# Causal masks of an attention kernel: GpSimd selects for the exponentials and the first query block, mask matmuls for the second

## The chip, the cores and the metric

One core of one Trainium2 chip. The time is the device time of one execution in microseconds (us); several runs are given by their median.

## The reference, cut to what matters

Input: four sequences of 256 tokens with 512 features, 32 heads of 16. All in float32.

```python
xn = layernorm(x)
q, k, v = split(xn @ qkv_w + qkv_b)          # 32 heads of 16, rope on q and k
scores = einsum('bqhd,bkhd->bhqk', q, k) / 4
scores = scores + (1 - tril(ones)) * -66504.0
probs = softmax(scores)
s = einsum('bhqk,bkhd->bqhd', probs, v).reshape(b, s, e) @ out_w + out_b
# LoRA experts: router logits, top 2 of 4, softmax gates
g = silu(sum over experts of gate * (xn @ A.T) @ B.T * 4)
out = x + s * g
```

## The kernel before

The four sequences (batches, b) follow one another, interleaved. Within a batch the 32 heads are taken in eight groups of four, U = 8 b + u; two groups make a pair s. Tokens are in two blocks of 128 (t = 0, 1). What an engine does in which order is written out by hand: `plan` sorts all steps by a tick, and every engine goes through the one list `ORDER` and does its own part of each step. `ATTENTION` gives the ticks of a pair's steps (100 ticks from pair to pair, so 400 to a batch), `ROW`, `FIRST`, `SECOND` and `LAST` those of a batch. An engine that waits in one step holds up all its later steps. The engines meet by counting semaphores only.

The steps of a group, with their lines:

- **row** (n = 3 U + i): scores with queries on the partitions, to find each query's maximum. i = 0 is query block 0 of all four heads (128 keys each), i = 1 and 2 are block 1 of two heads each (256 keys). TensorE first writes the causal mask into the bank's diagonal blocks with one matmul of tri_row by mask_id, a scaled identity (L767), and adds the scores to it (L771). Two PSUM banks (`row_bank`) take turns; row n waits until the maximum of n - 2 was taken (L762). VectorE takes the maximum (L623).
- **msplit, mt**: for a pair, VectorE splits the negated maxima into three bf16 parts (L632 to L635), TensorE transposes them (L779), ScalarE copies them to m_rows (L480) and issues a DMA from its queue into three rows of the stacked operands (L485).
- **tt** (n = 3 U + i): scores with keys on the partitions, the maximum already subtracted through those three rows. i = 0 and 1 are key block 0 of two heads each against all 256 queries, i = 2 is key block 1 of four heads against query block 1. Again a mask matmul first (tri_col, L796), then the scores (L800), in two banks (`t_bank`). ScalarE takes the exponential into `probs` (L497), which has six buffers.
- **pv, ov**: TensorE multiplies the exponentials by v and a column of ones, which gives the row sums (L823); it waits for the third exponential of its group (L808). ScalarE copies the result to o_t (L508).

Around it lie, for each batch, the layer norm (ln_stats, ln_apply, with small GpSimd operations L405, L406), transposes (xt), projections in float32 by three passes (proj, L712 to L719), rope on VectorE (L594, L596) with its last addition on GpSimd (L417), transposes of q and k and their split into bf16 parts (qkt; L611, L614, L615 on VectorE), the stacking DMAs (L359), the gates and experts, and the output (otok, ctxt, wo), whose last addition GpSimd does (L424). At the start ScalarE and GpSimd (or VectorE) also split the weights into a high and a low part (L438, L412; the last two pieces, wo_hi and wo_lo, are the output weights, which lie in the space of `probs` until then).

```python
ATTENTION = {
    ("row", 0): -10, ("row", 1): -4, ("row", 2): 17, ("row", 3): 32, ("row", 4): 40, ("row", 5): 58,
    ("msplit",): 63, ("mt",): 89, ("tt", 0): 123, ("tt", 1): 134, ("tt", 2): 140, ("tt", 3): 165,
    ("pv", 0): 171, ("ov", 0): 174, ("tt", 4): 174, ("tt", 5): 174, ("pv", 1): 204, ("ov", 1): 206,
}
```

Of the kernel before, what the change touches and what calls it, by code (L numbers as in the profile page):

```python
# [39 lines left out]
    ("msplit",): 63, ("mt",): 89, ("tt", 0): 123, ("tt", 1): 134, ("tt", 2): 140, ("tt", 3): 165,  # L40
# [45 lines left out]
def plan(NB, NU):  # L86
# [8 lines left out]
    for s in range(NB * NG):  # L95
        for name, tick in ATTENTION.items():
            kind, i = name[0], name[1:]
            if kind in ("row", "tt"):
# [25 lines left out]
def bass_attention_times_silu_lora(nc, x, w_all, bias, w_out, experts_b, rope, out):  # L124
# [15 lines left out]
    MID = (H - VCUT) * D  # L140
    MASK_ID = 163.0
# [17 lines left out]
    with ExitStack() as ctx:  # L159
# [45 lines left out]
        tri_col = sb("tri_col", [P, P], BF16)  # L205
# [4 lines left out]
        neg_half = sb("neg_half", [P, NT, 1])  # L210
        mx = sb("mx", [P, 2, NT, 8])
# [60 lines left out]
        row_full, row_max = sem("row_full"), sem("row_max")  # L272
        mp_ready = sem("mp_ready")
        m_in = [sem("m_in0"), sem("m_in1")]
        t_full, exp_done = sem("t_full"), sem("exp_done")
# [94 lines left out]
        def _(pool):  # L370
# [23 lines left out]
            masked(tri_col, MASK_TRI, ALU.is_gt, 1, -1).then_inc(masks_ready, 1)  # L394
# [4 lines left out]
            for step in ORDER:  # L399
# [26 lines left out]

        @block.scalar
        def _(act):
            act.dma_start(bias_raw, bias.rearrange("o (p j) -> (o p) j", p=P)).then_inc(bias_in, 16)
            for step in ORDER:  # L430
# [42 lines left out]
                if kind == "mt":  # L473
# [11 lines left out]
                    act.dma_start(stack[96:99, 0, 8 * g:8 * g + 8, :], m_rows[:, s % 2, :]).then_inc(m_in[s % 2], 16)  # L485
                if kind == "tt":
# [48 lines left out]
        def _(dve):  # L535
# [18 lines left out]
            for step in ORDER:  # L554
# [61 lines left out]
                if kind == "row":  # L616
# [5 lines left out]
                    dve.wait_ge(row_full, n_ + 1)  # L622
                    dve.tensor_reduce(m[:, t, h0:h1], row_bank[n_ % 2][:, :].rearrange("p (h n) -> p h n", h=h1 - h0),  # L623
# [84 lines left out]
        def _(pe):  # L708
# [14 lines left out]
            for step in ORDER:  # L723
# [28 lines left out]
                if kind == "row":  # L752
# [5 lines left out]
                    if n == 0:  # L758
                        pe.wait_ge(masks_ready, 4)
                    if n >= 2:  # L760

                        pe.wait_ge(row_max, n - 1)  # L762
# [4 lines left out]
                    pe.matmul(bank[:, :, t * P:(t + 1) * P], tri_row[:, :],  # L767
                              mask_id[:, :].unsqueeze(1).broadcast_to([P, len(heads), P]), start=True, stop=False,
                              skip_group_check=True)
                    for j, h in enumerate(heads):  # L770
                        last = pe.matmul(bank[:, j, :], stack[0:96, 0, 4 * u + h, t * P:(t + 1) * P],  # L771
                                         stack[0:96, 1, 4 * u + h, 0:width], start=False, stop=True,
# [9 lines left out]
                if kind == "tt":  # L782
# [7 lines left out]
                    if n >= 2:  # L790
# [5 lines left out]
                    pe.matmul(bank[:, :, 0:P], tri_col[:, :],  # L796
                              mask_id[:, :].unsqueeze(1).broadcast_to([P, len(heads), P]), start=True, stop=False,
                              skip_group_check=True)
                    for j, h in enumerate(heads):
                        last = pe.matmul(bank[:, j, :], stack[0:99, 1, 4 * u + h, kb * P:(kb + 1) * P],  # L800
                                         stack[0:99, 0, 4 * u + h, q0:S], start=False, stop=True,
                                         skip_group_check=True)
                    last.then_inc(t_full, 1)
                if kind == "pv":
# [3 lines left out]
                    pe.wait_ge(exp_done, 3 * U + 3)  # L808
# [94 lines left out]
```

## Time and profile before

| | |
|---|---|
| median of 3 runs | 272.05 us (270.95 to 274.22) |
| the profiled execution, its own time | 271.67 us |
| its span, first to last instruction | 269.9 us |
| TensorE busy (matmuls) | 242.4 us, 90% of the span |
| TensorE weight loads (overlap matmuls) | 179.6 us, 67% |
| VectorE busy | 186.1 us, 69% |
| ScalarE busy | 110.8 us, 41% |
| GpSimd busy | 53.1 us, 20% |
| mean granted TensorE clock | 0.977 |

In the rows, PE is TensorE, PEld its weight loads, DVE VectorE, ACT ScalarE, POOL GpSimd. `128x512 f32<-128x512 f32` is output from input in partitions x elements. A row in order of time begins with its start and its length in us; `[1.93 <-DVE m_parts L635]` is idle time of the engine before it and what ended it. Matmuls overlap one another, so the length of one is more than the distance to the next. Shares of busy time are means over stretches with different limits; the stretches have to be read one by one.

### The profile page before, as it was taken

The page shows a single profiled execution, that of the slowest core. Times are in us where ns is not written, and L with a number is a line of the kernel's source. Part 1 is how long each engine was busy: PE and PEld are TensorE (multiplying, and loading weights), DVE is VectorE, ACT ScalarE, POOL GpSimd, SP SyncE. Part 2 cuts the span into 40 slices and gives each one's busy share as a digit, 9 for nine tenths or more (in the row PEclk, how much of TensorE's full clock was granted, in tenths as well). Part 3 has the DMA queues.
Part 4 walks back from the last instruction along what each step waited for, and adds up shares of the span by engine and source line. Part 5 has one row for each costly group of instructions (what it writes and reads, how often), then busy time and mean ns, then how long its engine had stood idle before and what let it go on. Part 6 is the DMA issues. An engine that isn't in the chain of part 4 may idle for free.

```text
span 269.9 us, 5523 instructions
## 1 busy us (share of the span) xinstructions
PE 242.4 (90%) x1984; PEld 179.6 (67%) x1984; DVE 186.1 (69%) x426; ACT 110.8 (41%) x230; POOL 53.1 (20%) x66
## 2 busy tenths in 40 slices
PE   0698889979968789999999999999999989999993
PEld 0586777757644467778768687687777746766572
DVE  4867975673696974679959666599866578954361
ACT  3522341014643550355544343064736255644720
POOL 7264513613000111320001213110010100010103
PEclk9999799988998999999999999999999999999998
DMA  6992036665105465600332655300515665000001
GB/s 236 326 344 96 5 59 101 104 104 89 23 8 95 74 104 93 102 8 1 65 58 43 132 94 112 59 0 14 87 26 117 103 132 88 4 32 14 39 0 78
DMA packets 15144, 22.03 MB, mean 82 GB/s; under 512 B 4366, under 2 KB 4750, under 8 KB 15118
## 3 DMA queue, kind: packets, MB, share of 16 engines
q1 hardware_dynamic: 14542, 21.49, 37.4%
q8 instruction: 16, 0.26, 0.4%
q10 hardware_dynamic: 576, 0.21, 0.3%
q14 instruction: 10, 0.08, 0.1%
HBM read 6.73 MB, written 2.10 MB: 33 GB/s over the span
## 4 chain that ended last, share of the span: by engine, by line
PE 77%; DVE 8%; POOL 4%; DMA 4%; issue 3%; ACT 3%; POOLq 0%; ACTq 0%; DVEq 0%
PE misc_bank L712 12%; PE misc_bank L713 11%; PE misc_bank L714 11%; PE o_bank L823 8%; PE t_bank L800 7%; PE row_bank L771 6%; PE t_bank L796 5%; PE row_bank L767 5%; DMA stack<-m_rows 4%; PE misc_bank L719 3%; PE misc_bank L832 2%; PE misc_bank L749 1%; PE misc_bank L839 1%; DVE mx L623 1%; PE misc_bank L779 1%
## 5 line engine op out<-in xcount | busy, mean ns | idle before, releaser
L623 DVE TENSOR_REDUCE mx<-row_bank 128x2 f32<-128x512 f32 (+1 forms) x96 | 64.2, 684 | 23.3 <-PE row_bank L771 23.0
L497 ACT ACTIVATE probs<-t_bank 128x512 f32<-128x512 f32 x96 | 55.1, 597 | 32.4 <-PE t_bank L800 29.1
L712 PE MATMUL misc_bank<-w_hi,x_hi 128*128 128x512 f32 (+2 forms) x128 | 49.1, 383 | 1.4 <-DVE x_lo L582 1.0
L713 PE MATMUL misc_bank<-w_lo,x_hi 128*128 128x512 f32 (+2 forms) x128 | 45.6, 356 | 0.0
L714 PE MATMUL misc_bank<-w_hi,x_lo 128*128 128x512 f32 (+2 forms) x128 | 45.4, 355 | 0.0
L800 PE MATMUL t_bank<-stack 99*128 99x256 bf16 (+1 forms) x256 | 37.4, 247 | 0.0
L771 PE MATMUL row_bank<-stack 96*128 96x128 bf16 (+1 forms) x256 | 37.0, 249 | 0.0
L796 PE MATMUL t_bank<-mask_id,tri_col 128*128 128x256 bf16 (+1 forms) x96 | 30.1, 314 | 4.0 <-DMA stack<-m_rows 3.7
L767 PE MATMUL row_bank<-mask_id,tri_row 128*128 128x256 bf16 (+1 forms) x96 | 30.5, 317 | 2.2 <-DVE mx L623 2.2
L424 POOL TENSOR_TENSOR fin<-fin,xs 128x512 f32<-128x512 f32 x8 | 10.2, 1273 | 107.2 <-DVE fin L704 107.2
L417 POOL TENSOR_TENSOR qk_rot<-qk_rot,rope_sin_part 128x512 f32<-128x512 f32 x16 | 20.5, 1281 | 49.1 <-DVE rope_sin_part L596 49.1
L712 PEld LDWEIGHTS misc_bank<-w_hi,x_hi 128*128 128x128 f32 x128 | 25.6, 200 | 4.8 <-issue 1.2
L823 PE MATMUL o_bank<-probs,v_ones 128*17 128x128 f32 (+1 forms) x512 | 27.5, 334 | 0.0
L714 PEld LDWEIGHTS misc_bank<-w_hi,x_lo 128*128 128x128 f32 x128 | 25.2, 197 | 3.0
L508 ACT ACTIVATE o_t<-o_bank 128x256 f32<-128x256 f32 x32 | 12.3, 384 | 35.8 <-PE o_bank L823 35.8
L713 PEld LDWEIGHTS misc_bank<-w_lo,x_hi 128*128 128x128 f32 x128 | 25.4, 198 | 2.3
L800 PEld LDWEIGHTS t_bank<-stack 99*128 99x128 bf16 x256 | 22.6, 98 | 5.4
L771 PEld LDWEIGHTS row_bank<-stack 96*128 96x128 bf16 x256 | 22.7, 99 | 5.1
L594 DVE TENSOR_TENSOR qk_rot<-misc_bank,rope_t 128x512 f32<-128x512 f32 x16 | 11.1, 691 | 19.2 <-PE misc_bank L719 19.0
L823 PEld LDWEIGHTS o_bank<-probs,v_ones 128*17 128x17 f32 x512 | 11.9, 98 | 14.7 <-issue 6.8
L480 ACT ACTIVATE m_rows<-misc_bank 24x256 bf16<-24x256 bf16 x16 | 5.9, 367 | 28.1 <-PE misc_bank L779 28.1
L767 PEld LDWEIGHTS row_bank<-mask_id,tri_row 128*128 128x128 bf16 x96 | 9.3, 96 | 11.7 <-issue 9.4
(108 smaller groups left out, 350.4 us busy)
## 6 DMA issues: line engine op xcount, KB each, us to landing
stack<-parts SPq DMA_DIRECT2D x192, 64.0 KB, 2.4
stack<-in_w_all SPq DMA_DIRECT2D x4, 512.0 KB, 4.4
out<-fin SPq DMA_DIRECT2D x8, 256.0 KB, 2.3
xs<-in_x SPq DMA_DIRECT2D x3, 512.0 KB, 10.5
stack<-in_w_all SPq DMA_DIRECT2D x2, 580.0 KB, 6.8
probs<-in_w_out SPq DMA_DIRECT2D x2, 512.0 KB, 9.4
xs<-in_x SPq DMA_DIRECT2D x2, 256.0 KB, 3.0
ctx_n<-in_experts_b SPq DMA_DIRECT2D x2, 128.0 KB, 9.6
```

Source lines behind the costliest of these rows:

```text
L417: pool.tensor_tensor(qk_rot[:, t, w, :], qk_rot[:, t, w, :], rope_sin_part[:, r % 2, :], ALU.add).then_inc(rope_done, 1)
L497: nc.scalar.activation(probs[:, n % 6, :], t_bank[n % 2][:, :], ACT.Exp, scale=SCALE).then_inc(exp_done, 1)
L508: nc.scalar.activation(o_t[:, u, :], o_bank[:, 0:S], ACT.Copy).then_inc(o_copied, 1)
L623: dve.tensor_reduce(m[:, t, h0:h1], row_bank[n_ % 2][:, :].rearrange("p (h n) -> p h n", h=h1 - h0), AX.X, ALU.max).then_inc(row_max, 1)
L712: pe.matmul(bank, hi, rhs_hi, start=(k == 0), stop=False)
L713: pe.matmul(bank, hi, rhs_lo, start=False, stop=False)
L714: last = pe.matmul(bank, lo, rhs_hi, start=False, stop=False)
L767: pe.matmul(bank[:, :, t * P:(t + 1) * P], tri_row[:, :], mask_id[:, :].unsqueeze(1).broadcast_to([P, len(heads), P]), start=True, stop=False,
L771: last = pe.matmul(bank[:, j, :], stack[0:96, 0, 4 * u + h, t * P:(t + 1) * P], stack[0:96, 1, 4 * u + h, 0:width], start=False, stop=True ...
L796: pe.matmul(bank[:, :, 0:P], tri_col[:, :], mask_id[:, :].unsqueeze(1).broadcast_to([P, len(heads), P]), start=True, stop=False, skip_grou ...
L800: last = pe.matmul(bank[:, j, :], stack[0:99, 1, 4 * u + h, kb * P:(kb + 1) * P], stack[0:99, 0, 4 * u + h, q0:S], start=False, stop=True, ...
L823: last = pe.matmul(o_bank[32 * h:32 * h + D + 1, kb * P:S], v_ones[:, b % 2, kb, 8 * h + u, :], probs[:, n % 6, at:at + width], start=(kb ...
```

## The change

The tt steps lose their mask matmul, and so do the row steps with i = 0; the rows of block 1 keep theirs. Instead GpSimd sets the exponentials of masked pairs to zero in place (`affine_select`, on the first 128 columns of each head; for 2 or 4 heads), and pv waits for that (`causal_done`). For row i = 0, ScalarE copies the bank into a new SBUF tile `scores` of two buffers (rcopy), GpSimd writes the mask value over the masked pairs in it (rmask), and VectorE takes the maximum from there. The bank is free for the next row once the copy is done. The maxima get ticks of their own (rmax), later than their rows; msplit goes from 63 to 67, mt from 89 to 92. tri_col is not built any more. On TensorE the order of the steps stays but for ten rows that go one or two places ahead and six mt that go behind their next steps.

```diff
     ("row", 0): -10, ("row", 1): -4, ("row", 2): 17, ("row", 3): 32, ("row", 4): 40, ("row", 5): 58,
-    ("msplit",): 63, ("mt",): 89, ("tt", 0): 123, ("tt", 1): 134, ("tt", 2): 140, ("tt", 3): 165,
+    ("rcopy", 0): -8, ("rcopy", 3): 35, ("rmask", 0): -7, ("rmask", 3): 36, ("rmax", 0): 3, ("rmax", 1): 4,
+    ("rmax", 2): 22, ("rmax", 3): 44, ("rmax", 4): 47, ("rmax", 5): 63,
+    ("msplit",): 67, ("mt",): 92, ("tt", 0): 123, ("tt", 1): 134, ("tt", 2): 140, ("tt", 3): 165,
...
+    NSC = 2
...
+        scores = sb("scores", [P, NSC, 512])
...
             masked(tri_row, MASK_TRI, ALU.is_gt, -1, 1).then_inc(masks_ready, 1)
-            masked(tri_col, MASK_TRI, ALU.is_gt, 1, -1).then_inc(masks_ready, 1)
...
+                if kind == "rmask":
+
+                    U = step[1] // 3
+                    own = scores[:, U % NSC, :].rearrange("p (h n) -> p h n", h=4)
+                    pool.wait_ge(row_copied, U + 1)
+                    pool.affine_select(out=own, in_=own, compare_op=ALU.is_ge, fill=MASK / SCALE, base=0,
+                                       pattern=[[0, 4], [-1, P]], channel_multiplier=1).then_inc(row_masked, 1)
+                if kind == "tt":
+
+                    N = step[1]
+                    heads = 4 if N % 3 == 2 else 2
+                    own = probs[:, N % 6, :].rearrange("p (h n) -> p h n", h=heads)[:, :, 0:P]
+                    pool.wait_ge(exp_done, N + 1)
+                    pool.affine_select(out=own, in_=own, compare_op=ALU.is_ge, fill=0.0, base=0,
+                                       pattern=[[0, heads], [1, P]], channel_multiplier=-1).then_inc(causal_done, 1)
...
+                if kind == "rcopy":
+                    n = step[1]
+                    U = n // 3
+                    act.wait_ge(row_full, n + 1)
+                    if U >= NSC:
+                        act.wait_ge(row_max, 3 * (U - NSC) + 1)
+                    nc.scalar.activation(scores[:, U % NSC, :], row_bank[n % 2][:, :], ACT.Copy).then_inc(row_copied, 1)
...
-                if kind == "row":
+                if kind == "rmax":
...
-                    dve.wait_ge(row_full, n_ + 1)
-                    dve.tensor_reduce(m[:, t, h0:h1], row_bank[n_ % 2][:, :].rearrange("p (h n) -> p h n", h=h1 - h0),
+                    if i == 0:
+                        dve.wait_ge(row_masked, U + 1)
+                    else:
+                        dve.wait_ge(row_full, n_ + 1)
+                    source = scores[:, U % NSC, :] if i == 0 else row_bank[n_ % 2][:, :]
+                    dve.tensor_reduce(m[:, t, h0:h1], source.rearrange("p (h n) -> p h n", h=h1 - h0),
...
-                        pe.wait_ge(row_max, n - 1)
+                        if n % 3 == 2:
+                            pe.wait_ge(row_copied, (n - 2) // 3 + 1)
+                        else:
+                            pe.wait_ge(row_max, n - 1)
...
-                    pe.matmul(bank[:, :, t * P:(t + 1) * P], tri_row[:, :],
-                              mask_id[:, :].unsqueeze(1).broadcast_to([P, len(heads), P]), start=True, stop=False,
-                              skip_group_check=True)
+                    if i:
+                        pe.matmul(bank[:, :, t * P:(t + 1) * P], tri_row[:, :],
+                                  mask_id[:, :].unsqueeze(1).broadcast_to([P, len(heads), P]), start=True, stop=False,
+                                  skip_group_check=True)
...
-                    pe.matmul(bank[:, :, 0:P], tri_col[:, :],
-                              mask_id[:, :].unsqueeze(1).broadcast_to([P, len(heads), P]), start=True, stop=False,
-                              skip_group_check=True)
...
-                    pe.wait_ge(exp_done, 3 * U + 3)
+                    pe.wait_ge(causal_done, 3 * U + 3)
```

## Rows read from the trace of the kernel before

**Rows 1.** Busy time by stretch: us, PE, PEld, DVE, ACT, POOL (instructions), PE clock, DMA.

```profile
40.00:60.00 20.00, 17.96 (x100) 13.63 (x101) 13.25 (x22) 1.61 (x3) 7.95 (x5) 0.98 0.62 103
...
98.00:156.00 58.00, 58.00 (x499) 43.85 (x498) 42.60 (x102) 25.00 (x55) 8.83 (x10) 1.00 0.37 65
...
156.00:214.00 58.00, 58.00 (x499) 43.72 (x498) 41.68 (x99) 25.11 (x56) 7.80 (x7) 1.00 0.36 66
...
214.00:240.00 26.00, 24.80 (x255) 16.75 (x256) 20.06 (x60) 14.73 (x31) 0.38 (x1) 1.00 0.35 66
...
240.00:256.00 16.00, 15.77 (x162) 10.71 (x165) 7.43 (x19) 9.91 (x21) 2.54 (x2) 1.00 0.09 35
```

**Rows 2.** The chain that ended last, whole span: share by line (the line ends there).

```profile
by line: PE misc_bank L712 11.5%; PE misc_bank L713 10.8%; PE misc_bank L714 10.8%; PE o_bank L823 8.0%; PE t_bank L800 6.8%; PE row_bank L771 6.5%; PE t_bank L796 5.4%; PE row_bank L767 5.1%; DMA stack<-m_rows 3.9%; issue 2.8%; PE misc_ban
```

**Rows 3.** TensorE in order of time: start us, us, line, output and inputs, count.

```profile
100.02 0.38 PE L796 MATMUL t_bank<-mask_id,tri_col 128*128 128x512 bf16 x1
...
100.23 0.39 PE L800 MATMUL t_bank<-stack 99*128 99x128 bf16 x4
...
107.18 0.27 PE L796 MATMUL t_bank<-mask_id,tri_col 128*128 128x256 bf16 x1
...
107.29 0.38 PE L800 MATMUL t_bank<-stack 99*128 99x256 bf16 x2
```

**Rows 4.** Groups by line: shapes, count, busy us, mean ns, idle before.

```profile
L497 ACT ACTIVATE probs<-t_bank 128x512 f32<-128x512 f32 x96 | 55.1, 597 | 32.4 <-PE t_bank L800 29.1 <-POOL wo_lo L412 2.3
...
L382 POOL TENSOR_SCALAR_AFFINE_SELECT ident<-ident 128x128 f32<-128x128 f32 x1 | 0.3, 294 | 0.1
...
L381 POOL MEMSET ident<- 128x128 f32 x1 | 0.2, 205 | 0.1
...
L387 POOL MEMSET pick_rows<- 128x512 f32 x1 | 0.5, 527 | 0.0
```

**Rows 5.** Column masks (L796) by stretch, 214 to 256 us: PE and PEld busy.

```profile
214.00:240.00 26.00, 5.33 (x17) 1.64 (x17) 1.00 0.35 66
...
240.00:256.00 16.00, 3.72 (x12) 1.15 (x12) 1.00 0.09 35
```

**Rows 6.** VectorE and GpSimd in order of time, 22 to 32 us.

```profile
22.99 0.43 DVE L614 CAST parts<-part_rest 128x512 bf16<-128x512 f32 x1
...
27.50 1.00 DVE L614 CAST parts<-part_rest 128x512 bf16<-128x512 f32 x1
...
28.53 3.04 DVE L615 TENSOR_TENSOR parts<-part_rest,parts 128x512 bf16<-128x512 f32 x1
...
26.94 1.27 POOL L417 TENSOR_TENSOR qk_rot<-qk_rot,rope_sin_part 128x512 f32<-128x512 f32 x1 [0.25 <-DVE rope_sin_part L596]
...
28.17 2.85 POOL L412 TENSOR_TENSOR w_lo<-stack,w_hi 128x1160 fp32r<-128x1160 f32 x1
```

**Rows 7.** GpSimd, VectorE, TensorE and the m_rows transfer, 46 to 62 us.

```profile
46.02 2.86 POOL L412 TENSOR_TENSOR wo_lo<-probs,wo_hi 128x1024 fp32r<-128x1024 f32 x1
...
50.62 0.69 DVE L594 TENSOR_TENSOR qk_rot<-misc_bank,rope_t 128x512 f32<-128x512 f32 x1 [0.23 <-POOL qk_rot L417]
...
55.80 1.26 POOL L417 TENSOR_TENSOR qk_rot<-qk_rot,rope_sin_part 128x512 f32<-128x512 f32 x1 [2.52 <-DVE rope_sin_part L596]
...
56.35 0.74 DVE L632 TENSOR_SCALAR m_parts<-mx 128x16 bf16<-128x16 f32 x1
...
57.86 0.27 PE L779 MATMUL misc_bank<-ident_b,m_parts 128*24 128x128 bf16 x2 [1.93 <-DVE m_parts L635]
...
58.57 2.79 DMA stack<-m_rows
...
61.29 2.37 POOL L412 TENSOR_TENSOR wo_lo<-probs,wo_hi 128x1024 fp32r<-128x1024 f32 x1 [4.23 <-ACT wo_hi L438]
```

**Rows 8.** The chain that ended last, 253 to 257 us: start, us, what.

```profile
253.01 0.78 PE o_bank L823 x16
...
254.44 0.23 PE t_bank L800 x4
...
255.66 0.77 PE o_bank L823 x16
```

More of the change, by code:

```diff
@@ L97, in plan @@
             kind, i = name[0], name[1:]
-            if kind in ("row", "tt"):
+            if kind in ("row", "rcopy", "rmask", "rmax", "tt"):
                 step = (kind, 6 * s + i[0])
@@ L204, in bass_attention_times_silu_lora @@
         tri_row = sb("tri_row", [P, P], BF16)
-        tri_col = sb("tri_col", [P, P], BF16)
         ln_st = sb("ln_st", [P, NT, 6])
@@ L271, in bass_attention_times_silu_lora @@
         stack_in = [sem(f"stack_in{u}") for u in range(NU)]
-        row_full, row_max = sem("row_full"), sem("row_max")
+        row_full, row_copied, row_masked = sem("row_full"), sem("row_copied"), sem("row_masked")
+        row_max = sem("row_max")
         mp_ready = sem("mp_ready")
         m_in = [sem("m_in0"), sem("m_in1")]
-        t_full, exp_done = sem("t_full"), sem("exp_done")
+        t_full, exp_done, causal_done = sem("t_full"), sem("exp_done"), sem("causal_done")
         o_full, o_copied = sem("o_full"), sem("o_copied")
@@ L758, in _ @@
                     if n == 0:
-                        pe.wait_ge(masks_ready, 4)
+                        pe.wait_ge(masks_ready, 3)
                     if n >= 2:
-                        pe.wait_ge(row_max, n - 1)
+                        if n % 3 == 2:
+                            pe.wait_ge(row_copied, (n - 2) // 3 + 1)
+                        else:
+                            pe.wait_ge(row_max, n - 1)
                     heads = range(4) if i == 0 else range(2 * i - 2, 2 * i)
@@ L766, in _ @@
                     width = 512 // len(heads)
-                    pe.matmul(bank[:, :, t * P:(t + 1) * P], tri_row[:, :],
-                              mask_id[:, :].unsqueeze(1).broadcast_to([P, len(heads), P]), start=True, stop=False,
-                              skip_group_check=True)
+                    if i:
+                        pe.matmul(bank[:, :, t * P:(t + 1) * P], tri_row[:, :],
+                                  mask_id[:, :].unsqueeze(1).broadcast_to([P, len(heads), P]), start=True, stop=False,
+                                  skip_group_check=True)
                     for j, h in enumerate(heads):
                         last = pe.matmul(bank[:, j, :], stack[0:96, 0, 4 * u + h, t * P:(t + 1) * P],
-                                         stack[0:96, 1, 4 * u + h, 0:width], start=False, stop=True,
+                                         stack[0:96, 1, 4 * u + h, 0:width], start=(i == 0 and j == 0), stop=True,
                                          skip_group_check=True)
@@ L795, in _ @@
                     bank = t_bank[n % 2][:, :].rearrange("p (h n) -> p h n", h=len(heads))
-                    pe.matmul(bank[:, :, 0:P], tri_col[:, :],
-                              mask_id[:, :].unsqueeze(1).broadcast_to([P, len(heads), P]), start=True, stop=False,
-                              skip_group_check=True)
                     for j, h in enumerate(heads):
                         last = pe.matmul(bank[:, j, :], stack[0:99, 1, 4 * u + h, kb * P:(kb + 1) * P],
-                                         stack[0:99, 0, 4 * u + h, q0:S], start=False, stop=True,
+                                         stack[0:99, 0, 4 * u + h, q0:S], start=(j == 0), stop=True,
                                          skip_group_check=True)
```

## The prediction

> **What bounds the kernel now.** I read the busy times stretch by stretch first [rows 1]. From 98 to 214 us TensorE is busy 58.00 of 58 us in each of two equal stretches, at a granted clock of 1.00 (2.4 GHz): two whole batches of eight head groups, where nothing but the length of TensorE's own queue counts. VectorE is at 42.60 of 58 there, ScalarE at 25.00, GpSimd at 8.83. From 214 us on the same holds nearly (24.80 of 26, 15.77 of 16). Before 98 us it doesn't: in 40 to 60 us TensorE is busy 17.96 of 20 and waits for others. Second, the chain that ended last [rows 2]: the column masks (L796) hold 5.4% of the 269.9 us span, 14.6 us, the row masks (L767) 5.1%, 13.8 us. Matmuls overlap, so what a mask is worth is not its duration but the distance between starts [rows 3]: 100.02 to 100.23 for a 512-column mask, 0.21 us; 107.18 to 107.29 for a 256-column one, 0.11 us.
>
> **What goes.** A head group has three tt steps with masks of 256, 256 and 512 columns, and one row step (i = 0) with a 512-column mask. All four go: 0.11 + 0.11 + 0.21 + 0.21 = 0.64 us of TensorE queue per group, 20.5 us over 32 groups. The weight loads that go with them overlap matmuls and count nothing. The building of tri_col goes too; it sits on GpSimd before the first data and is covered by them.
>
> **What comes, per group.** ScalarE copies one row bank, 128x512 from PSUM: the exponential of the same shape takes 0.597 us [rows 4], so 8 x 0.6 = 4.8 us per batch on top of 25.00 of 58. Not a bound. GpSimd gets four selects: two of 128x256, two of 128x512 elements (the row scores and the third tt). The only select on record is 128x128 in 0.294 us [rows 4]. Memsets of 128 and 512 elements take 0.205 and 0.527, so about 0.10 us is fixed; a select is then 0.10 + 0.194 per 128 elements: 0.49 us for 256, 0.88 us for 512. Bounds: with the memset's slope only (0.322 more for 384 elements) 0.62 for 512 and 0.40 for 256; with nothing fixed 1.18 and 0.59. I take the middle values, since the select's row is the only one of its kind. A group costs 2 x 0.49 + 2 x 0.88 = 2.74 us (2.04 to 3.54), a batch 21.9, with the old 8.83 30.7 us of the 52.9 that would be left of 58.00 - 8 x 0.64. GpSimd is no bound at either end (25.2 to 37.2). VectorE's maximum of a first block now reads SBUF instead of PSUM; I leave it at the same price.
>
> **What is dearer than it looks.** GpSimd and VectorE stand in each other's way. The cast L614 takes 0.43 us at 22.99, but 1.00 at 27.50, while GpSimd's addition runs from 26.94 to 28.21; the subtraction L615 that starts at 28.53 takes 3.04 us and ends half a microsecond after GpSimd's at 31.02 [rows 6]. L632, on 16 elements a partition, takes 0.74 us and ends with the addition that began at 55.80 [rows 7]. So I count VectorE instructions that work from SBUF alone as held until the GpSimd instruction in flight is done. By the code a batch has about 40: 16 of msplit, 8 of qkt, 2 of ln_apply, 14 of the gates. With GpSimd in flight 30.7 / 52.9 = 58% of the time, and 0.4 us left on average (half of 0.49 to 1.28), that is 40 x 0.58 x 0.4 = 9.3 us: VectorE goes from 42.6 to 51.9 us in a stretch of 52.9. (The Trainium skill, SBUF — State Buffer, section "Who interferes with whom", states it as a rule: the shared pair of ports is an exclusive lock that whoever is first holds for its whole instruction; it names casts and tensor_scalar in two-port modes and tensor_tensor with two SBUF inputs, and says that a reduction never contends. The trace agrees in the three rows above. Without the rule's effect the steady stretches would give their whole 10.2 us below; with all of it, as in the second rival, almost none.)
>
> **The sum by stretches.**
> *Steady, 98 to 214 us:* gross 2 x 8 x 0.64 = 10.2 us. Bounds per batch: no loss, 5.1; VectorE setting the pace at 51.9 plus a third of its old idle time (15.4 / 3), 57.0, a gain of 1.0. I take the middle, 3.05, so -6.1 us.
> *Late, 214 us to the end:* 17 + 12 column masks are still to come [rows 5], 9.7 groups x 0.43 = 4.2, and some seven row masks (an estimate: rows run up to a pair ahead of tt) x 0.21 = 1.5: gross 5.7. Back comes: the last two groups gain nothing (1.3), since pv now waits for exponential and select behind its tt; in the last pair, pv at 253.01, two tt, pv at 255.66 [rows 8], 2.65 us of which must hold pv 0.78, o_t, two exponentials of 0.6 and a select of 0.88: 0.9 us too long once the masks are out. The row of the running maximum goes to SBUF by DMA; 2.79 us [rows 7] have less matmul work above them and mt is issued later: 0.6. Net -2.9.
> *Start, to 98 us:* here the new steps sit on the path. rmask 0 stands in GpSimd's queue behind wo_lo, which runs 46.02 to 48.88 [rows 7]; its maximum, and two more, then precede the rope of (1,1,0) on VectorE, which started at 50.62 and now starts at about 51.7. rmask 3 stands behind that rope's addition on GpSimd: done at about 55.1, VectorE waiting for it; the next rope ends near 57.7, the last maximum at 58.3, msplit is held by the addition behind the rope until 59.0. mt, at 57.86 in the profile, comes at about 59.8: +2.0. What is late next: ScalarE's queue has the third copy and the second w_out cast behind mt, so wo_lo, at 61.29, comes near 63.5, and the first exponential waits for it. Behind that the two sides cancel by my estimate: where TensorE sets the pace before 98 us I count three of the eight groups' masks, 1.9 us, and the eight VectorE instructions of four qkt in a row that can be held cost 8 x 0.58 x 0.4 = 1.9. Net +2.0, bounds -1 (the queue order costs nothing) and +4.
> Sum: 271.67 (span 269.9 and 1.8 around it) + 2.0 - 6.1 - 2.9 = 264.7. The median of the runs is 0.4 above the profiled execution: 265.0.
>
> **Rivals.**
> *All of it counts:* VectorE is rarely held, the start costs nothing: 271.67 - 10.2 - 5.7 and 0 to 2 at the start, 253.8 to 256; with the end's loss 258. For: TensorE at 58.00 of 58. Against: the three held instructions. 252 to 259, chance 0.17.
> *Forecast:* 259 to 268, chance 0.51.
> *The lock sets the pace* (the rule named above, taken whole): VectorE at 57 us a batch or more, steady gain 0 to 2, start +3 to +4: 271.7 + 3.5 - 1 - 2.9 = 271.3, 268 to 273. For: 51.9 of 52.9 by the sum above; against: reductions and all PSUM reads, some 35 of the 42.6 us, show no such stretching. Chance 0.18.
> *Slower: VectorE waits for the select of the first block.* The chain TensorE, ScalarE, GpSimd, VectorE takes 0.4 + 0.6 + 0.88 us plus its place in two queues, and everything behind rmax (rope, misc banks, x_lo) waits with it. There are eight such waits a batch. VectorE's idle time, 52.9 - 42.6 = 10.3 us, absorbs 1.3 us each; above 1.9 us each the batch is longer than before. At 2.5 us it takes 42.6 + 20 = 62.6: +4.6 a batch, with +2 at the start and no late gain 271.7 + 9.2 + 2 = 283; range 273 to 285. For: two waits at the start behave so; against: in the steady stretch the plan has 12 to 13 ticks, 1.8 us, (58 us over 400 ticks) between row and its maximum. Chance 0.14.
>
> **The numbers.** The likeliest case gives 265.0. The range 254 to 273 leaves out a third of the first rival and the slower one, 0.2 together. The likeliest case's own range is 259 to 268. Faster by over 1% (under 269.3; about what a measurement can tell): 0.51 + 0.17 + 0.05 = 0.73. Within 1%: the rest of the second rival, 0.13. Slower: the third rival, 0.14.
>
> **What would show it.** L796 is gone, L767 has 64 instead of 96. In the steady stretches TensorE's busy time falls under its length, with gaps that end on VectorE (mx, or a misc bank). L614, L615 and L632 to L635 have larger means; L623's mean stays near 0.684. Selects last 0.40 to 0.59 and 0.62 to 1.18 us. At the start mt comes 2 us later. Near the end pv waits for a select. Wrong would be: selects of over 1.7 us for 512 elements (GpSimd then needs 8 x 5.1 + 8.8 = 50 of 52.9 us), VectorE's busy time unchanged (then the first rival), or TensorE's granted clock falling in the steady stretches because of new gaps.

## The result: 298.81 us, a tenth slower

The changed kernel takes 298.81 us (median of 4 runs, 297.64 to 300.26) against 271.52 (270.95 to 274.22) for the kernel before: a ratio of 1.0994, 95% interval 1.0940 to 1.1049. That is 27.3 us slower where 6.5 us faster was forecast, and outside the range of 254 to 273. The profiled execution took 300.26 us with a span of 297.0.

The masks did leave TensorE, and GpSimd did take them. Busy times and clock of the kernel after (busy us, share of the span, instructions; then the granted clock in 40 slices), where before had 242.4 (90%) for TensorE and a mean clock of 0.977:

```profile
PE 240.9 (81%) x1856; PEld 173.9 (59%) x1856; DVE 193.9 (65%) x426; ACT 125.7 (42%) x262; POOL 119.1 (40%) x192
...
PEclk9999999969857769979999999999999987995999
```

128 matmuls are gone, yet TensorE's busy time fell by 1.5 us only, and its idle time rose from 27.5 us (269.9 - 242.4) to 56.1. Busy time by stretch, to be held against [rows 1] (columns as there: length, PE, PEld, DVE, ACT, POOL, granted clock, DMA):

```profile
63.00:83.00 20.00, 15.11 (x137) 12.22 (x135) 12.77 (x24) 9.97 (x23) 6.75 (x11) 0.84 0.21 35
83.00:103.00 20.00, 14.80 (x126) 7.57 (x124) 13.47 (x41) 9.43 (x21) 8.68 (x18) 0.67 0.43 70
116.00:174.00 58.00, 50.92 (x442) 37.95 (x442) 44.17 (x100) 28.53 (x63) 24.77 (x41) 0.97 0.30 55
174.00:233.70 59.70, 52.56 (x455) 38.36 (x453) 42.95 (x96) 28.17 (x62) 24.27 (x38) 1.00 0.31 57
```

The last two hold most of a batch each (442 and 455 of 464 matmuls). Before, TensorE was busy 58.00 of 58; now it is busy 50.92 of 58.00 and 52.56 of 59.70. It no longer sets the pace, though no other engine is near its limit (VectorE 44.17, GpSimd 24.77). What is left is waiting, and the view of what TensorE waited for names it (us in total, times, longest):

```profile
PE row_bank L804 <- DVE mx L652: 13.7, 13, 4.5
...
PE row_bank L800 <- ACT scores L510: 8.8, 12, 2.0
PE misc_bank L812 <- DVE m_parts L664: 7.4, 5, 2.4
PE o_bank L853 <- POOL probs L435: 2.9, 7, 0.7
```

The same view of the kernel before:

```profile
PE t_bank L796 <- DMA stack<-m_rows: 3.7, 4, 1.1
PE misc_bank L779 <- DVE m_parts L635: 3.5, 2, 1.9
PE row_bank L767 <- DVE mx L623: 2.2, 2, 1.2
```

Left out is the wait for the first xn, 9.0 us here and 9.2 before. New are the waits of a row for a maximum (13.7 + 2.4 at L800, before 2.2), of a row for ScalarE's copy (8.8), and a longer one for msplit. And VectorE, on whose maxima TensorE waits, waits itself for the select of the first block:

```profile
DVE mx L652 <- POOL scores L427: 31.2, 15, 3.9
```

Four theories were tested; the names are those of the recorded expectations. **Ring:** the row's new path over TensorE, ScalarE, GpSimd and VectorE is too long, and TensorE's next rows wait with it (the prediction's slower rival, with the place in ScalarE's queue added). **Lock:** GpSimd's selects hold VectorE. **Late pv:** pv waits for the selects on the exponentials. **Order**, which came in with the fifth run: the maxima stand at later places in VectorE's queue, behind steps that wait for something else, and that alone costs time, select or not.

### The profile page after: what moved, and what is told of

It reads as the page before. It is cut to its first block, busy times and chain, and to the rows that moved or that the text cites. A ratio compares the mean times of both kernels' runs of the same rounds, so it can differ in the third digit from the quotient of the medians.

```text
span 297.0 us, 5487 instructions
## 1 busy us (share of the span) xinstructions
PE 240.9 (81%) x1856; PEld 173.9 (59%) x1856; DVE 193.9 (65%) x426; ACT 125.7 (42%) x262; POOL 119.1 (40%) x192
## 4 chain that ended last, share of the span: by engine, by line
PE 42%; DVE 27%; issue 9%; POOL 9%; ACT 8%; ACTq 3%; DMA 1%; POOLq 1%; DVEq 0%
DVE mx L652 9%; PE misc_bank L741 8%; PE misc_bank L742 7%; PE misc_bank L743 7%; PE o_bank L853 4%; PE t_bank L830 4%; ACT scores L510 3%; PE row_bank L804 3%; DVE parts L640 3%; POOL scores L427 3%; ACTq L503 2%; DVE part_rest L636 2%; PE misc_bank L748 2%; DVE parts L639 2%; POOL probs L435 2%
## 5 line engine op out<-in xcount | busy, mean ns | idle before, releaser
L435 POOL TENSOR_SCALAR_AFFINE_SELECT probs<-probs 128x256 f32<-128x256 f32 (+1 forms) x96 | 46.8, 494 | 69.3 <-ACT probs L522 68.0
L522 ACT ACTIVATE probs<-t_bank 128x512 f32<-128x512 f32 x96 | 55.2, 600 | 35.4 <-PE t_bank L830 32.4
L804 PE MATMUL row_bank<-stack 96*128 96x128 bf16 (+1 forms) x256 | 40.9, 266 | 13.8 <-DVE mx L652 13.7
L741 PE MATMUL misc_bank<-w_hi,x_hi 128*128 128x512 f32 (+2 forms) x128 | 50.1, 391 | 2.4 <-POOL w_lo L415 1.3
L652 DVE TENSOR_REDUCE mx<-scores 128x4 f32<-128x512 f32 x32 | 21.8, 683 | 31.5 <-POOL scores L427 31.2
L652 DVE TENSOR_REDUCE mx<-row_bank 128x2 f32<-128x512 f32 x64 | 41.8, 680 | 0.0
L804 PEld LDWEIGHTS row_bank<-stack 96*128 96x128 bf16 x256 | 22.2, 105 | 21.1 <-issue 19.1
L853 PE MATMUL o_bank<-probs,v_ones 128*17 128x128 f32 (+1 forms) x512 | 29.8, 354 | 3.0 <-POOL probs L435 2.9
L427 POOL TENSOR_SCALAR_AFFINE_SELECT scores<-scores 128x512 f32<-128x512 f32 x32 | 20.4, 637 | 29.1 <-ACT scores L510 28.4
L510 ACT ACTIVATE scores<-row_bank 128x512 f32<-128x512 f32 x32 | 19.1, 597 | 23.1 <-PE row_bank L804 21.6
L800 PE MATMUL row_bank<-mask_id,tri_row 128*128 128x256 bf16 x64 | 19.1, 299 | 11.2 <-ACT scores L510 8.8
L830 PEld LDWEIGHTS t_bank<-stack 99*128 99x128 bf16 x256 | 21.2, 106 | 11.7 <-issue 6.0
```

The costliest lines, as they stand in the source:

```text
L427: pool.affine_select(out=own, in_=own, compare_op=ALU.is_ge, fill=MASK / SCALE, base=0, pattern=[[0, 4], [-1, P]], channel_multiplier=1).t ...
L435: pool.affine_select(out=own, in_=own, compare_op=ALU.is_ge, fill=0.0, base=0, pattern=[[0, heads], [1, P]], channel_multiplier=-1).then_i ...
L510: nc.scalar.activation(scores[:, U % NSC, :], row_bank[n % 2][:, :], ACT.Copy).then_inc(row_copied, 1)
L522: nc.scalar.activation(probs[:, n % 6, :], t_bank[n % 2][:, :], ACT.Exp, scale=SCALE).then_inc(exp_done, 1)
L652: dve.tensor_reduce(m[:, t, h0:h1], source.rearrange("p (h n) -> p h n", h=h1 - h0), AX.X, ALU.max).then_inc(row_max, 1)
L741: pe.matmul(bank, hi, rhs_hi, start=(k == 0), stop=False)
```

## The experiments

Each time is a median, each ratio is to the kernel before in runs on the same chip, with its 95% interval. The change has three parts that can be taken apart: the selects on the exponentials, the copy and select on the rows, and the new ticks.

**The selects on the exponentials alone.** The kernel before, with tri_col and L796 gone and the selects of the tt steps in, all ticks as before.

```diff
-                    pe.matmul(bank[:, :, 0:P], tri_col[:, :],
...
+                if kind == "tt":
...
+                    pool.affine_select(out=own, in_=own, compare_op=ALU.is_ge, fill=0.0, base=0,
...
-                    pe.wait_ge(exp_done, 3 * U + 3)
+                    pe.wait_ge(causal_done, 3 * U + 3)
```

> The kernel before with only the tt half of the change: GpSimd selects on the exponentials, no column masks on TensorE, rows and their ticks as before. Ring theory (the loss comes from the row path, in which ScalarE's copy of the first block stands behind m_rows and its DMA issue, and VectorE, and then TensorE's next row, wait for copy and select): without that path the gain of 32 x 0.43 = 13.8 us arrives less 2 to 4 us at start and end, 260 to 264 us. Lock theory (VectorE is held by GpSimd's selects, 47 of the 68 us of selects are still there): most of the loss stays, over 280 us. Late-pv theory (pv waits for the select): slower than before as well, about 280.

269.6 us, 0.9899 (0.9854 to 0.9944): 1% faster. No range held it: the gain is some 3 us where Ring had 9 to 13, and Lock and Late pv had a loss. This half isn't the loss. **The rows alone**, that is the kernel after with the column masks back on TensorE:

> The changed kernel with the column masks back on TensorE and no selects on exponentials; the first block's rows still go over ScalarE, GpSimd and VectorE. Ring theory: the ring is whole and the column masks come on top in part, 295 to 305 us. Lock theory: a third of the selects is left, so a third of the loss: 275 to 282. Late-pv theory: as before, 262 to 272.

296.25 us, 1.0871 (1.0795 to 1.0947), in Ring's range. The loss is in the row half, or in the ticks that came with it.

**The masks left out**, nothing in their place and old ticks:

```diff
-                    pe.matmul(bank[:, :, t * P:(t + 1) * P], tri_row[:, :],
-                              mask_id[:, :].unsqueeze(1).broadcast_to([P, len(heads), P]), start=True, stop=False,
-                              skip_group_check=True)
+                    if i:
+                        pe.matmul(bank[:, :, t * P:(t + 1) * P], tri_row[:, :],
...
-                    pe.matmul(bank[:, :, 0:P], tri_col[:, :],
```

> The kernel before with the same mask matmuls left out (all column masks, row masks of the first block) and nothing in their place, so scores there stay unmasked; everything else and all ticks as before. It measures what the removal alone is worth. By start-to-start distances 32 x 0.64 = 20.5 us if TensorE sets the pace throughout, 250 to 254; by the forecast's stretches (10.2 + 5.7 and about 2 at the start) 253 to 256. If VectorE or the DMA of m_rows comes up as the next limit, 258 to 264.

264.01 us, 0.9678 (0.9586 to 0.9770), span 261.6: the case of a next limit, at its upper edge. So 8.3 us of span is all that this removal is worth when nothing takes its place. The busy line and TensorE's new waits:

```profile
PE 225.2 (86%) x1856; PEld 166.9 (64%) x1856; DVE 185.2 (71%) x426; ACT 108.5 (41%) x230; POOL 52.1 (20%) x66
...
PE misc_bank L780 <- DVE m_parts L635: 7.0, 8, 2.0
PE t_bank L798 <- DMA stack<-m_rows: 4.3, 4, 1.5
PE t_bank L798 <- ACT probs L497: 2.4, 6, 1.1
```

TensorE gets 17.2 us shorter (242.4 to 225.2) and idles 8.9 us more (27.5 to 36.4): its waits for msplit go from 3.5 us in all to 7.0. From the pv of U = 6 to that of U = 14, one batch, it takes 55.3 us instead of 57.9: 2.6 us, half of the 5.1 of the prediction's gross.

**The order alone.** The kernel before with all its masks on TensorE; only the maxima become steps of their own at the ticks of the changed kernel, msplit and mt too.

```diff
+    ("rmax", 0): 3, ("rmax", 1): 4, ("rmax", 2): 22, ("rmax", 3): 44, ("rmax", 4): 47, ("rmax", 5): 63,
-    ("msplit",): 63, ("mt",): 89, ("tt", 0): 123, ("tt", 1): 134, ("tt", 2): 140, ("tt", 3): 165,
+    ("msplit",): 67, ("mt",): 92, ("tt", 0): 123, ("tt", 1): 134, ("tt", 2): 140, ("tt", 3): 165,
...
-                if kind == "row":
+                if kind == "rmax":
```

> The kernel before (all masks by matmul, no copies, no selects) with the ticks of the changed kernel for VectorE's maxima, msplit and mt: only the order on VectorE and the place of mt change. If the later place of the maxima is what delays TensorE's rows: 285 to 295 us. Ring theory (the wait for copy and select within the queue is what costs): 271 to 277.

295.89 us, 1.0899 (1.0818 to 1.0980): 24.3 us, without one copy or select. That is a little over the range for late maxima and far over Ring's. The first of TensorE's waits, at 2.2 us before:

```profile
PE row_bank L767 <- DVE mx L623: 24.2, 20, 4.0
```

The order is enough for a loss of nearly this size. It isn't the whole account, since this kernel still has the masks whose removal gave 8.3 us; what is left over is told apart further down. Then its two parts, first the maxima at the new ticks with msplit and mt left at 63 and 89:

> The kernel before, all masks by matmul; only VectorE's six maxima of a pair stand at the changed kernel's ticks (5 to 13 later than their rows); msplit and mt at their old ticks 63 and 89. Theory of the late maxima (a row waits for the maximum two rows before it, and that now stands behind VectorE steps that wait themselves): nearly the whole 24 us, 290 to 296. Theory of the late mt: 271 to 276.

and msplit and mt at 67 and 92 with the maxima left in place:

> The kernel before with msplit at 67 and mt at 92 instead of 63 and 89, the maxima at their rows' ticks: the other half of the order change. Theory of the late maxima: 270 to 274. Theory of the late mt: 285 to 295.

The maxima alone: 293.49 us, 1.0796 (1.0735 to 1.0857), 22.4 us, as the late maxima had it. msplit and mt alone: 276.80, 1.0215 (1.0150 to 1.0279), 5.7 us, between its two ranges; there TensorE waits 7.8 us for the m_rows transfer (3.7 before). By the two kernels' `ORDER`, fifteen of the sixteen mt (not six, as said above of the change) now stand one or two steps later on TensorE, behind the first row of the next pair. The two parts don't add up (28.1 against 24.3); why, no run here shows.

How a later maximum costs time is seen in VectorE's and TensorE's rows of the kernel with only the maxima moved. VectorE (start, us, operation, in brackets the idle time before and what ended it):

```profile
144.66 0.18 DVE L635 TENSOR_TENSOR m_parts<-m_rest,m_parts 128x16 bf16<-128x16 f32 x1
149.18 0.69 DVE L704 SCALAR_TENSOR_TENSOR fin<-fin,misc_bank 128x512 f32<-128x512 f32 x1 [4.34 <-PE misc_bank L719]
150.16 0.42 DVE L650 TENSOR_TENSOR ctx_lo<-misc_bank,ctx_hi 128x256 fp32r<-128x256 f32 x1 [0.29 <-ACT ctx_hi L519]
150.50 2.05 DVE L623 TENSOR_REDUCE mx<-row_bank 128x4 f32<-128x512 f32 x3
```

and TensorE beside it:

```profile
147.78 0.39 PE L771 MATMUL row_bank<-stack 96*128 96x128 bf16 x4
...
149.10 0.38 PE L771 MATMUL row_bank<-stack 96*128 96x256 bf16 x2
151.32 0.27 PE L767 MATMUL row_bank<-mask_id,tri_row 128*128 128x256 bf16 x1 [0.85 <-DVE mx L623]
```

The row of 147.78 is in its bank at 148.17, while VectorE stands idle, but its maximum is queued behind the addition L704, which waits for the last matmul of the output projection (L719, 148.75), and behind ctx_lo, which waits for ScalarE. So it is taken at 150.50, 2.7 us after the row began. Both row banks are full by then, and TensorE, which also goes through its steps in order, stands still for 0.85 us until 151.32, with all that is behind that row. Before, the maximum stands ahead of the same addition (VectorE's rows in the same part of the batch):

```profile
139.46 0.69 DVE L623 TENSOR_REDUCE mx<-row_bank 128x4 f32<-128x512 f32 x1 [2.55 <-PE row_bank L771]
140.44 0.69 DVE L704 SCALAR_TENSOR_TENSOR fin<-fin,misc_bank 128x512 f32<-128x512 f32 x1 [0.28 <-PE misc_bank L719]
141.04 0.68 DVE L623 TENSOR_REDUCE mx<-row_bank 128x2 f32<-128x512 f32 x1
```

The row (139.04 on TensorE) has its maximum taken 0.4 us after it began; VectorE waits first, and TensorE doesn't.

(The Trainium skill, PSUM — Partial Sum Buffer, section "Engine vs sequencer instructions", says that the queues of ScalarE, VectorE and GpSimd are strictly first in, first out. The trace agrees: of VectorE's 4.34 us of idle time, the last 1.0 us pass with a finished row in the bank.) What VectorE itself waits for turns round. Before:

```profile
DVE mx L623 <- PE row_bank L771: 23.0, 25, 3.2
...
DVE fin L704 <- PE misc_bank L719: 9.3, 7, 2.7
```

With the maxima late:

```profile
DVE fin L704 <- PE misc_bank L719: 22.6, 7, 4.3
DVE mx L623 <- PE row_bank L771: 11.3, 11, 2.8
```

and TensorE's waits for a maximum go from 2.2 us to 21.7, in 19 places:

```profile
PE row_bank L767 <- DVE mx L623: 21.7, 19, 3.7
```

While a maximum waits for its row, TensorE is at work; while a row waits for a maximum, TensorE stands still.

**What the copy and the select add.** ScalarE's copy ahead of mt in its queue (one tick earlier for rcopy 0):

> The changed kernel with one number changed: the copy of a pair's first row on ScalarE at tick -9 instead of -8, which puts it ahead of the step mt (m_rows and the issue of its DMA) in ScalarE's queue. Ring theory, place on ScalarE: a link of 0.38 + 0.73 + 0.08 us goes out of the ring at each of the 16 pairs, up to 16 x 1.2 = 19 us where it decides: 278 to 288. If instead GpSimd's queue or VectorE's order closes the ring, 294 to 299. Lock and late-pv theories: no change, 297 to 300.

293.21 us, 1.0721 (1.0623 to 1.0820): 5.6 us less than the changed kernel (7.4 by the two ratios), between the ranges. The select of the rows left out, the maximum straight from the copy:

> The changed kernel without GpSimd's select on the first block's scores; VectorE takes the maximum straight from ScalarE's copy, so that block's maximum runs over keys that should be masked. Ring theory: a link of 0.64 + 0.15 us leaves each of the 32 rounds, up to 25 us where it decides, less where ScalarE's queue does: 280 to 290. If the order on VectorE alone costs, 297 to 300. Lock theory: 20 of 68 us of selects go, about 290.

286.69, 1.0549 (1.0478 to 1.0621): 12.1 us less, in Ring's range and not in that of Order alone: in the changed kernel the select does cost time on top of the order. VectorE's wait of 31.2 us for the select becomes one of 19.2 us for the copy. Thirty-two copies by ScalarE in the kernel before, from SBUF and read by nobody:

```diff
+                if kind == "rcopy":
+                    n = step[1]
+                    U = n // 3
+                    act.wait_ge(row_full, n + 1)
+                    nc.scalar.activation(scores[:, U % NSC, :], xs[:, 0, 0, :], ACT.Copy)
```

> The kernel before with 32 idle copies on ScalarE: 128x512, from SBUF, at the places in ScalarE's queue where the opened-ring kernels have theirs, each waiting for its row's matmuls as there; nobody reads the result and no bank waits for it. It prices ScalarE's part alone. ScalarE-queue theory: exponentials, m_rows and misc evacuations come later, 276 to 282 (most of the 8.5 us that the rows-only kernel with the opened ring stands over the kernel before). Order theory: 271 to 274.

272.57, 1.0019 (0.9987 to 1.0051): 32 copies, 20.1 us of ScalarE's time, cost nothing as such. By these runs, what costs is what waits for copy and select. The chain that ended last of the kernel after, in order of time, shows one turn of it:

```profile
150.93 0.23 PE misc_bank L812 x2
...
151.18 0.38 ACT m_rows L498
151.58 0.73 ACTq L503
...
152.41 0.61 ACT scores L510
...
153.16 0.65 POOL scores L427
153.83 1.88 DVE mx L652 x3
```

mt, its copy, 0.73 us of issuing its DMA on ScalarE's queue, only then the copy of the row, the select, and three maxima in a row because the two behind the first one had to wait as well: from 151.18 to 155.71, 4.53 us, no work of TensorE is in the chain. TensorE itself stands still for 1.8 us of it: 0.58 for the copy, 0.16 for the m_rows transfer and 1.06 for a maximum. That last wait is the usual one: the next group's first row (L804, 13.7 of the 16.1 us that rows wait for maxima) needs the bank of a row of block 1, whose maximum VectorE takes only behind that of block 0, with its copy and select. The maxima share one semaphore, which counts them in this order.

**The ring opened.** Block 0's maxima get a count of their own and stand late (ticks 20 and 59), those of block 1 are back at their rows' ticks, msplit and mt at 63 and 89, copy and select a little earlier.

```diff
+    ("rcopy", 0): -9, ("rcopy", 3): 33, ("rmask", 0): -8, ("rmask", 3): 35, ("rmax", 0): 20, ("rmax", 1): -4,
+    ("rmax", 2): 17, ("rmax", 3): 59, ("rmax", 4): 40, ("rmax", 5): 58,
+    ("msplit",): 63, ("mt",): 89, ("tt", 0): 123, ("tt", 1): 134, ("tt", 2): 140, ("tt", 3): 165,
...
-                            pe.wait_ge(row_max, n - 1)
+                            pe.wait_ge(row_max, 2 * (n // 3) - 1 + (n % 3))
```

> The changed kernel with the ring opened: maxima of block 1 are counted by a semaphore of their own and taken at the ticks of the kernel before; those of block 0 (after copy and select) come later, before msplit, and no row of TensorE waits for them any more (its banks were free after the copy anyway). msplit and mt have their old ticks. All matmuls, copies and selects are those of the changed kernel. Ring theory: nearly all of the loss goes, 264 to 272 us. Lock theory and late-pv theory: about 295, since nothing in GpSimd's work changes.

283.99 us, 1.0467 (1.0381 to 1.0553), between the two ranges: 14.8 us of the 27.3 are back (by count, order and ticks together; no run has the count alone changed), and the wait for a maximum is no longer among TensorE's first. In its place:

```profile
PE misc_bank L812 <- DVE m_parts L664: 10.1, 7, 2.3
PE o_bank L853 <- POOL probs L434: 8.4, 13, 1.2
PE row_bank L800 <- ACT scores L509: 4.3, 5, 1.6
```

Block 0's maxima earlier, at 6 and 47, so that msplit isn't late:

> As the kernel with the opened ring (283.99 us), with one difference: the two maxima of block 0 stand earlier in VectorE's queue, at ticks 6 and 47 instead of 20 and 59, as early as copy and select allow. Order theory (what counts is which VectorE steps the maxima stand behind, and how soon msplit can begin): msplit no longer has two maxima right in front of it, mt waits less (10.1 us of TensorE's idle time end on msplit there): 276 to 281. If ScalarE's copies cost by their place in its queue: no change, 282 to 286. If VectorE now waits at the maxima for the select: 286 to 292.

283.70, 1.0407 (1.0343 to 1.0470): no difference that these runs can tell. TensorE waits 7.5 us for msplit instead of 10.1, but rows wait 4.5 us for maxima again, instead of 1.0. Without the selects on the exponentials (column masks by matmul again):

> As the kernel with the opened ring, but with column masks by matmul and no selects on exponentials. Ring theory: 268 to 274, some 25 us under the rows-only kernel with the ring closed (296.25). If the selects on exponentials, and not the ring, set the time, this is the faster of the two by 10 or more.

280.08, 1.0285 (1.0218 to 1.0352): 3.9 us less than with them, but still 8.5 over before, and neither case of its expectation. TensorE waits 8.7 us for msplit and 3.9 for the copy there. I found no row half that costs nothing; how the rest divides into late msplit, late copy and clock (0.968) stays open.

**Can the half that gains gain more?** pv two ticks later and the fifth tt six earlier, to give the selects room:

> The kernel with the tt half alone (269.6 us) with other ticks for four steps: tt 4 at 168 (ahead of pv 0), pv 0 at 173, pv 1 at 206, ov two behind their pv. It gives the selects more room ahead of pv. Late-pv theory: the 12 us of TensorE's and its weight loads' idle time that end on a select there shrink, 264 to 268. Order theory: the queue order of TensorE and ScalarE is touched too, so 266 to 274, either side of 269.6.

269.39, 0.9885 (0.9812 to 0.9957), as without, in the range of Order. Selects for the third tt only:

> Only the third tt of each group (512 columns) is masked by GpSimd; the first two keep their matmuls; rows as before. TensorE gains 32 x 0.21 = 6.7 us of queue instead of 13.8, GpSimd does a third of the selects (20 of 47 us). If TensorE's queue sets the price: 270 to 271. If the selects' time on GpSimd and the holding of VectorE cost as much as they give: 267 to 269, better than all three.

272.74, 1.0025 (0.9984 to 1.0066): no gain, over both ranges. Rows and msplit four ticks earlier, against the late msplit:

> The kernel with the tt half and more room before pv (269.39 us) with all rows and msplit 4 ticks earlier, mt where it was. If msplit, and with it mt, is what limits there (7.5 us of TensorE's idle time end on msplit in the tt half): 264 to 268. If only the order counts in itself, any shift of rows against the other steps can lose: 270 to 280.

271.05, 0.9990 (0.9952 to 1.0028): the gain is gone, as its second case had it; TensorE's wait for msplit falls from 9.0 us to 3.6, that for a maximum rises from 3.1 to 6.3. The best kernel of the study that still masks everything is the one with the column masks alone replaced, 1% under the kernel before, at the edge of what can be told apart.

## Why the prediction was wrong, by its steps

**The step that failed: the moved maxima were priced at nothing in the steady stretch.** The prediction compared the ticks between a row and its maximum (12 to 13, 1.8 us) with the time of copy and select, and found them ample. It didn't ask which VectorE steps now stand ahead of the maximum, and what these wait for. Alone, this term measures +22.4 us; with msplit and mt, whose delay was counted once at the start (+2.0) and 0.6 at the end, +24.3. The sum had 6.1 us less for the steady stretch; from the pv of U = 6 to that of U = 22 the changed kernel takes 9.0 us more. The trace of before had what it took: VectorE idles before L594 (19.0 us) and L704 (9.3 us) for TensorE, and the maxima stood ahead of such steps, where the change puts them behind.

**The slower rival** (chance 0.14, 273 to 285) had the right direction and the right place, VectorE's maxima, and its 4.6 us more a batch is near what the two middle batches show (5.2 and 3.8). By its own condition that was luck. The condition was a wait of over 1.9 us at each of the eight selects of a batch; from 116 to 174 us VectorE waits for a select twice, 2.9 us in all, and over the whole kernel 31.2 us at 32 selects, under 1.0 each. The same order without any select loses more in those batches (7.1 and 8.0, with the masks still on TensorE); the select left out of the changed kernel takes 3.6 and 0.9 us off them.

**The gross was too large.** 10.2 + 5.7 us were forecast, and the masks left out give 8.3. The distance between starts [rows 3] is right for a mask in a full queue, and TensorE's busy time did fall by 17.2; but "TensorE busy 58.00 of 58" doesn't say how little later the next wait comes. It came at once: of the 5.1 us of a batch 2.6 were left, and the waits that grew are those for msplit, the m_rows transfer and the exponentials.

**The selects** were dearer in the forecast than on the chip: 0.49 and 0.88 us against

```profile
L435 POOL TENSOR_SCALAR_AFFINE_SELECT probs<-probs 128x256 f32<-128x256 f32 x64 | 26.4, 416 | 66.4 <-ACT probs L522 66.2
L435 POOL TENSOR_SCALAR_AFFINE_SELECT probs<-probs 128x512 f32<-128x512 f32 x32 | 20.8, 650 | 3.0 <-ACT probs L522 1.8
L427 POOL TENSOR_SCALAR_AFFINE_SELECT scores<-scores 128x512 f32<-128x512 f32 x32 | 20.4, 637 | 29.1 <-ACT scores L510 28.4
```

(line, shapes and count; busy us, mean ns; idle before). That is inside the bounds given, and GpSimd, 24.77 of 58, is no bound, as forecast.

**VectorE held by GpSimd**: +9.3 us a batch forecast, and over the whole kernel it is 7.8 (186.1 to 193.9). It is there: L640, L663 and L711 took 839, 174 and 221 ns in the kernel before and are longer now, while the maxima aren't (683 ns and, for block 1, 680; before 685 and 683).

```profile
L640 DVE TENSOR_TENSOR parts<-part_rest,parts 128x512 bf16<-128x512 f32 x16 | 14.2, 889 | 0.6
L663 DVE CAST m_parts<-m_rest 128x16 bf16<-128x16 f32 x16 | 3.9, 241 | 0.5
L711 DVE TENSOR_TENSOR gm_raw<-ar,g_exp 128x64 f32<-128x64 f32 x8 | 3.2, 446 | 0.1
...
L652 DVE TENSOR_REDUCE mx<-scores 128x4 f32<-128x512 f32 x32 | 21.8, 683 | 31.5 <-POOL scores L427 31.2
```

Part of the error is GpSimd's share, 24.77 of 58 (43%) where 58% was reckoned; why the rest of the holds didn't come, no run here shows. The hold cannot explain the result: the order alone, with GpSimd at its old 53.1 us, is 24.3 us slower. (The rule weighed in the prediction, from the Trainium skill's SBUF — State Buffer, "Who interferes with whom", is borne out in kind: reductions untouched, casts stretched.)

**The start.** mt was to come 2.0 us later than at 57.86 [rows 7] and came 0.6 later:

```profile
53.82 0.69 DVE L652 TENSOR_REDUCE mx<-scores 128x4 f32<-128x512 f32 x1 [2.00 <-POOL scores L427]
...
58.45 0.37 PE L812 MATMUL misc_bank<-ident_b,m_parts 128*24 128x128 bf16 x2 [2.39 <-DVE m_parts L664]
```

The select of rmask 3 does stand behind the addition, as told, and VectorE does wait for it, 2.00 us, but it is done at 53.79 and not at 55.1. The start was bad all the same, later on: by the pv of U = 6 the kernel is 8.4 us behind (115.97 against 107.60).

**The end.** In the last pair 0.9 us was to be missing between two pv, 2.65 us apart before [rows 8]. TensorE's rows there:

```profile
275.95 0.84 PE L853 MATMUL o_bank<-probs,v_ones 128*17 128x256 f32 x16
...
279.68 0.84 PE L853 MATMUL o_bank<-probs,v_ones 128*17 128x256 f32 x16 [0.47 <-POOL probs L435]
...
282.73 0.85 PE L853 MATMUL o_bank<-probs,v_ones 128*17 128x256 f32 x16 [0.67 <-POOL probs L435]
```

The last two are now 3.05 us apart, and TensorE's wait of 0.67 us between them ends on a select: right in kind, and smaller than forecast (0.40 us more than before).

**The clock** was named as what would make it wrong, "falling in the steady stretches because of new gaps". It fell, but mostly outside them: 0.84 and 0.67 in 63 to 103 us, 0.97 and 1.00 in 116 to 174 and 174 to 233.7.

Added up against the kernel with the masks left out, which has the same 1856 matmuls: busy 240.9 - 225.2 = 15.7 us, idle 56.1 - 36.4 = 19.7, together the 35.4 us between the spans (297.0 - 261.6). The busy part goes with the lower clock: busy time by mean granted clock is nearly the same in both, 240.9 x 0.920 = 221.6 and 225.2 x 0.980 = 220.7. No run tests the clock by itself.

**What the order explains, and what it doesn't.** The starts of pv for the groups U = 6, 14 and 22 cut each kernel's span into four stretches. Against the kernel before, in us:

| stretch | before | changed | order alone | masks left out | mean clock, before and changed |
|---|---|---|---|---|---|
| start to U = 6 | 107.6 | +8.4 | +3.7 | 0.0 | 0.95, 0.87 |
| U = 6 to 14 | 57.9 | +5.2 | +7.1 | -2.6 | 1.00, 0.97 |
| U = 14 to 22 | 51.0 | +3.8 | +8.0 | -3.4 | 1.00, 1.00 |
| U = 22 to the end | 53.5 | +9.8 | +4.1 | -2.4 | 0.98, 0.89 |
| span | 269.9 | +27.1 | +23.0 | -8.3 | 0.977, 0.920 |

In the two middle stretches order and removal, added (15.1 - 6.0 = 9.1), come to the changed kernel's 9.0: there the late order is enough for the whole loss. At the start and the end, where the clock is lower, the changed kernel loses 12.6 us more than the two together. The select left out gives back 9.2 us there and 4.5 in the middle, so the parts don't simply add up. How much of the rest is waiting for copy and select and how much is clock, no run here parts.

## What to carry to other kernels

When a step is moved in an engine's queue, list what now stands ahead of it and what each of those waits for; a step on whose result another engine's full queue depends has to stand ahead of every step that waits, even if it is then itself the one that waits. Before adding up what a busy engine will save, leave the work out and look which wait ends next: an engine at 100% may be only a few per cent from its next partner. And a row that waits for one maximum gets it only behind all that stand ahead of it in VectorE's queue: the one that comes late over a long path goes last, and needs a count of its own for that.

## What the runs showed of the hardware

The two longest waits of TensorE for a maximum were followed by its lower clock. With only the order changed, TensorE waits 24.2 us for maxima, and all of these waits but one are under 1.6 us. From 120 to 240 us, with only such waits, the granted clock stays at 1.00 (2.4 GHz). At the one of 4.04 us it falls to 0.50, the level of 1.2 GHz (a row of TensorE, then busy times by stretch, with the clock third from the end):

```profile
79.68 0.37 PE L767 MATMUL row_bank<-mask_id,tri_row 128*128 128x256 bf16 x1 [4.04 <-DVE mx L623]
...
80.00:84.00 4.00, 4.00 (x23) 2.71 (x21) 1.51 (x3) 1.69 (x3) 0.00 (x0) 0.50 0.52 89
84.00:88.00 4.00, 4.00 (x40) 2.26 (x39) 2.36 (x7) 2.28 (x6) 0.00 (x0) 0.79 0.62 100
120.00:180.00 60.00, 53.73 (x472) 40.33 (x471) 42.54 (x101) 24.80 (x54) 8.13 (x9) 1.00 0.32 58
```

The mean over that kernel, 0.984, hides this. In the changed kernel TensorE stands idle for 4.53 us before the row at 81.15, and the clock is at 0.50 from 80 to 88 us. There it doesn't come back at once: from 83 to 103 us the mean is 0.67, a mixture of the two levels, with TensorE busy 14.80 of the 20 us and idle for 1.05, 1.44 and 1.29 us in between. The length of one wait doesn't tell it: with the masks left out, the clock is at 0.50 from 96 to 100 us, soon after a wait of 1.98 us that ended at 92.80. (The Trainium skill, TensorE: Matmul & The Clock Gate, Part 1, has the lower level as the default and activity as what releases the full one. The falls are in line with that; why the one kernel was back at 1.00 after 88 us and the other was not, no run here shows.)

A select by GpSimd on f32 in place takes 0.29 us for 128 elements a partition [rows 4], 0.42 for 256 and 0.64 to 0.65 for 512.
